# Graph attention, 128 graphs: the output projection one slot later, and the slot loop unrolled

## What was changed

The projection of a graph moves from the end of its context's slot to the next slot, behind the scores and the transposes of the probabilities and ahead of the query and key products. VectorE's residual addition moves in its own slot from ahead of the masks to behind `pt_lo`. The loop of four slots is written out, so every wait is on a constant, and the extra waits of the loop body (`long_met`) are gone.

```diff
-LOOP_FROM, LOOP_TO = RING, GRAPHS - 2 * RING
...
+SLOTS = tuple(Slot(n) for n in range(FIRST, LAST))
...
-            slots(dve, slot, near=range(-1, 9), turns=((2, -2), (2, -1)))
+            for s in SLOTS:
+                slot(s)
...
@@ VectorE @@
             def slot(s):
                 if s.has(0):
                     dve.wait_ge(edges_done, s.at(1))
-                if s.has(-2):
-                    h = s.half(0)
-                    dve.wait_ge(proj_done, s.at(-1))
-                    dve.wait_ge(x_bf_done, s.at(-1))
-                    nc.vector.tensor_tensor(resid[:, h, :], o_ps[:, 0:HID], x_bf[:, (s.j - 2) % RING, :],
-                                            ALU.add).then_inc(resid_done, 1)
-                if s.has(0):
-                    long_met(dve, s, keys_zeroed, 1)
...
                                                 ALU.subtract).then_inc(pt_lo_done[part], 1)
                 if s.has(-2):
                     h = s.half(0)
+                    dve.wait_ge(proj_done, s.at(-1))
+                    dve.wait_ge(x_bf_done, s.at(-1))
+                    nc.vector.tensor_tensor(resid[:, h, :], o_ps[:, 0:HID], x_bf[:, (s.j - 2) % RING, :],
+                                            ALU.add).then_inc(resid_done, 1)
                     dve.wait_ge(resid_done, s.at(-1))
...
@@ TensorE @@
             def projection(s):
-                pe.wait_ge(ctx_lo_done, s.at(0))
-                if s.after(2):
-                    pe.wait_ge(resid_done, s.at(-1))
+                pe.wait_ge(ctx_lo_done, s.at(-1))
+                if s.after(3):
+                    pe.wait_ge(resid_done, s.at(-2))
...
                 if s.has(-1):
                     transposed_probs(s)
+                if s.has(-2):
+                    projection(s)
                 if s.qk():
                     qk_products(s, 0)
                     qk_products(s, 1)
...
                 if s.has(1):
                     values(s)
-                if s.has(-1):
-                    projection(s)
-
-            slots(pe, slot, near=range(-1, 8), turns=((RING, 1),))
+            for s in SLOTS:
+                slot(s)
```

More of the change, by code:

```diff
@@ L31, with __init__ @@
 FIRST, LAST = -5, GRAPHS + 2
-LOOP_FROM, LOOP_TO = RING, GRAPHS - 2 * RING
 QK_CHUNKS = ((("q", 0), ("k", 0), ("q", 1)), (("k", 1), ("q", 2), ("k", 2)))
 class Slot:
-    def __init__(self, n, j, near, turns):
-        self.n, self.j, self.near, self.turns = n, j, near, turns
+    def __init__(self, n):
+        self.n, self.j = n, n % RING
     def at(self, d):
-        return self.n + d if self.near is None else self.near[self.j + d]
+        return self.n + d
     def turn(self, d, ring):
-        if self.turns is None:
-            return 16 * ((self.n + d) // ring) + 16
-        return self.turns[ring, (self.j + d) // ring]
+        return 16 * ((self.n + d) // ring) + 16
     def has(self, d):
-        return self.near is not None or 0 <= self.n + d < GRAPHS
+        return 0 <= self.n + d < GRAPHS
     def after(self, d):
-        return self.near is not None or self.n >= d
+        return self.n >= d
     def qk(self):
-        return self.near is not None or -2 <= self.n < GRAPHS - 2
+        return -2 <= self.n < GRAPHS - 2
     def half(self, d):
@@ L209, in slot @@
                     if s.after(-1):
-                        long_met(sp, s, x_loaded[jx], 16)
                         sp.wait_ge(xt_done, s.at(2))
@@ L215, in slot @@
                     if s.after(0):
-                        long_met(sp, s, adj_loaded[s.j], 16)
                         sp.wait_ge(edges_done, s.at(1))
@@ L219, in slot @@
                 if s.has(-2):
-                    long_met(sp, s, stored[s.half(0)], 16)
                     sp.wait_ge(normed_done, s.at(-1))
                     sp.dma_start(out[s.at(-2)], normed[:, s.half(0), :]).then_inc(stored[s.half(0)], 16)
-            slots(sp, slot, near=range(-2, 9))
+            for s in SLOTS:
+                slot(s)
             for j in range(2):
@@ L246, in slot @@
                     ja = (s.j + 1) % RING
-                    long_met(pool, s, adj_loaded[ja], 16)
                     pool.wait_ge(adj_loaded[ja], s.turn(1, RING))
@@ L254, in slot @@
                     h = s.half(0)
-                    long_met(pool, s, mean_done, 1)
                     pool.wait_ge(mean_done, s.at(-1))
@@ L266, in slot @@
                     nc.gpsimd.tensor_tensor(p, p, r, ALU.mult).then_inc(probs_done, 1)
-            slots(pool, slot, near=range(-1, 6), turns=((RING, 0), (RING, 1)))
+            for s in SLOTS:
+                slot(s)
         @block.scalar
@@ L336, in slot @@
                     nc.scalar.copy(v_hi[:, s.half(1), :], b_ps[:, 0:HID]).then_inc(v_hi_done, 1)
-            slots(act, slot, near=range(0, 9))
+            for s in SLOTS:
+                slot(s)
         @block.vector
```

## What the kernel has to compute

```python
q = _heads(x @ Wq + bq)
k = _heads(x @ Wk + bk)
v = _heads(x @ Wv + bv)
scores = jnp.einsum('bhqd,bhkd->bhqk', q, k) / np.sqrt(64)
probs = jax.nn.softmax(scores + where(adj, 0.0, -9e15), axis=-1)
ctx = jnp.einsum('bhqk,bhkd->bhqd', probs, v)      # heads merged afterwards
x = _layernorm(x + ctx @ Wf + bf)
```

## The kernel as it stood

| what | before |
|---|---|
| median of 3 runs | 1294.64 us (1294.15 to 1295.05) |
| span of the profiled execution | 1292.6 us |
| TensorE matmul busy | 1254.1 us (97%) |
| VectorE busy | 1076.8 us (83%) |
| ScalarE busy | 913.9 us (71%) |
| GpSimd busy | 457.0 us (35%) |
| time for two slots, in the middle | 19.5 us |
| chain that ended last | PE 77%, ACT 14%, DVE 7% |

### Its profile

How to read it: one execution, slowest core, us unless ns; L and a number is a source line. 1 busy time by engine, 2 the same in 40 slices (tenths; PEclk the granted TensorE clock), 3 DMA queues, 4 the chain that set the end, 5 groups by cost and what they waited for, 6 DMA issues and landing times.

```text
span 1292.6 us, 29893 instructions
## 1 busy us (share of the span) xinstructions
PE 1254.1 (97%) x9222; PEld 1208.3 (93%) x9222; DVE 1076.8 (83%) x3539; ACT 913.9 (71%) x2885; POOL 457.0 (35%) x647
## 2 busy tenths in 40 slices
PE   4999999999999999999999999999999999999995
PEld 3999999999999999999999999999999999999994
DVE  5788888888888888888888888888888888888885
ACT  3777677677677777777767767767767777776773
POOL 1233333333333333333333333333333333333332
PEclk9999999999999999999999999999999999999998
DMA  4011111111111111111111111111111111111100
GB/s 125 21 39 46 44 38 42 47 38 38 51 38 38 51 38 38 51 38 38 50 39 38 46 43 38 44 45 38 42 47 38 38 51 38 38 47 42 39 26 25
DMA packets 58258, 55.24 MB, mean 43 GB/s; under 512 B 23808, under 2 KB 58240, under 8 KB 58240
## 3 DMA queue, kind: packets, MB, share of 16 engines
q1 hardware_dynamic: 58240, 55.01, 14.2%
HBM read 29.82 MB, written 25.17 MB: 43 GB/s over the span
## 4 chain that ended last, share of the span: by engine, by line
PE 77%; ACT 14%; DVE 7%; issue 1%; DMA 1%; SPq 0%; POOL 0%; POOLq 0%; ACTq 0%; DVEq 0%
PE o_ps L464 8%; PE pc_ps L489 6%; PE b_ps L466 6%; PE b_ps L465 6%; PE b_ps L464 6%; DVE ctx_lo L437 6%; PE o_ps L466 5%; PE o_ps L465 5%; ACT ctx_hi L324 5%; ACT k_hi L302 5%; ACT probs L286 4%; PE a_ps L464 4%; PE sc_ps L465 4%; PE a_ps L466 4%; PE sc_ps L466 4%; PE sc_ps L464 4%
## 5 line engine op out<-in xcount | busy, mean ns | idle before, releaser
L312 ACT CAST pt_hi<-pc_ps 128x512 fp32r<-128x512 f32 (+1 forms) x256 | 110.1, 483 | 308.9 <-PE pc_ps L489 308.9
L286 ACT ACTIVATE probs<-neg_scores,neg_max 128x128 f32<-128x128 f32 x768 | 302.4, 396 | 7.6 <-DVE neg_max L368 1.0
L266 POOL TENSOR_TENSOR probs<-probs,prob_inv 128x768 f32<-128x768 f32 x128 | 188.4, 1472 | 322.2 <-DVE prob_inv L442 322.2
L368 DVE CUSTOM_DVE_ANT_0 neg_scores<-sc_ps,edge_bias 128x128 f32<-128x128 f32 x768 | 172.5, 287 | 17.0 <-PE sc_ps L466 15.0
L244 POOL TENSOR_TENSOR x_bf<-x_in,out_bias 128x384 f32<-128x384 f32 x128 | 128.7, 1006 | 143.2 <-DVE resid L398 125.7
L437 DVE TENSOR_TENSOR ctx_lo<-pc_ps,ctx_hi 64x384 fp32r<-64x384 f32 x256 | 141.7, 553 | 26.6 <-ACT ctx_hi L324 24.9
L464 PE MATMUL o_ps<-wf_hi,ctx_hi 128*128 128x384 f32 x384 | 143.6, 374 | 9.1 <-DVE ctx_lo L437 5.2
L257 POOL TENSOR_SCALAR var_eps<-mean_var 128x1 f32<-128x1 f32 x128 | 28.4, 222 | 345.2 <-DVE mean_var L424 345.2
L286 ACT ACTIVATION_READ_ACCUMULATOR probs<-neg_scores,neg_max 128x1 f32 x768 | 145.2, 189 | 0.0
L464 PE MATMUL b_ps<-wv_hi,xt_hi 128*128 128x384 f32 x384 | 140.9, 367 | 0.7 <-DVE k_lo L385 0.7
L413 DVE TENSOR_TENSOR pt_lo<-pc_ps,pt_hi 128x512 fp32r<-128x512 f32 (+1 forms) x256 | 130.9, 553 | 0.5 <-ACT pt_hi L312 0.5
(11 more groups left out here) (101 smaller groups left out, 4103.9 us busy)
## 6 DMA issues: line engine op xcount, KB each, us to landing
x_in<-in_x_dram SPq DMA_DIRECT2D x128, 192.0 KB, 2.4
out_dram<-normed SPq DMA_DIRECT2D x128, 192.0 KB, 1.9
adj_in<-in_adj_dram SPq DMA_DIRECT2D x128, 16.0 KB, 2.0
stage_q<-in_L_gnn_Wq_dram SPq DMA_DIRECT2D x1, 576.0 KB, 4.0
stage_k<-in_L_gnn_Wk_dram SPq DMA_DIRECT2D x1, 576.0 KB, 5.1
stage_v<-in_L_gnn_Wv_dram SPq DMA_DIRECT2D x1, 576.0 KB, 6.3
stage_f<-in_L_gnn_Wf_dram SPq DMA_DIRECT2D x1, 576.0 KB, 7.3
bf_row<-in_L_gnn_bf_dram SPq DMA_DIRECT2D x1, 192.0 KB, 7.2
```

Of the source, the lines that this page charges most:

```text
L266: nc.gpsimd.tensor_tensor(p, p, r, ALU.mult).then_inc(probs_done, 1)
L286: last = nc.scalar.activation(probs[:, s.half(0), cols], neg_scores[:, cols], ACT.Exp, scale=-1.0, bias=neg_max[:, s.half(0), h:h + 1], ac ...
L312: nc.scalar.copy(pt_hi[:, cols], pc_ps[:, cols]).then_inc(pt_hi_done[part], 1)
L368: last = nc.vector.tensor_tensor_reduce(out=neg_scores[:, cols], in0=sc_ps[:, cols], in1=edge_bias[:, s.half(0), :], scale=-1.0, scalar=FL ...
```

## A guess before measuring

With the projection no longer as cover, TensorE would wait for `k_lo` and the probabilities. A pair of slots goes from 19.5 to about 21.1 us, about 100 us over 63 pairs: 1392 us, range 1345 to 1420.

## Timing with the edit

Run time went up by 8.6%.

| what | before | after |
|---|---|---|
| median time | 1294.66 us (1294.15 to 1295.05) | 1405.91 us (1405.55 to 1407.99) |
| span of the profiled execution | 1292.6 us | 1404.4 us |
| two slots in the middle | 19.48 us | 21.27 us |
| matmul busy | 1254.1 us (97%) | 1257.7 us (90%) |
| mean granted clock of TensorE | 0.996 of full speed | 0.996 of full speed |

The change makes the kernel slower: ratio 1.0857, 95% interval 1.0843 to 1.0871. The work and the clock are the same, and the difference is waiting.

The account below looks back on a forecast made before the run.

Parts of the forecast that it names:

- The even slot: After an even slot, transposes wait for GpSimd's normalized probabilities until 607.72; next products start near 610.0 instead of 609.31, 0.7 us later.
- The odd slot: After an odd slot, scores wait for the last `k_lo`; next products come 1.2 us later, ScalarE catching up about 0.2 us.
- The stall that was removed: TensorE's projection waits for `ctx_lo` behind the values; the change removes this stall, about 0.3 us a slot.
- the way to 1250 us: Rival: `k_lo` and probabilities come early enough, so only the stall falls away, 0.6 us a pair; 0.05 for faster by over 0.2%.
- Unrolling saves a little: Writing out the slot loop saves a little: the last pairs, unrolled already, took 19.4 us instead of 19.5.

## Afterwards

### Why the prediction was right

**The main cause.** The kernel became slower because the output projection no longer stands ahead of the next graph's scores on TensorE. There it filled 1.66 us (606.00 to 607.66 before) in which ScalarE, VectorE and GpSimd finished the low part of the keys (`k_lo`) and the normalized probabilities. Now TensorE comes to both too early, waits, and does the projection afterwards. With TensorE's order alone put back, and everything else of the change kept, the kernel took 1301.2 us instead of 1405.9. With the projection put between the scores and the transposes it took 1355.7 us, and the wait for the probabilities was gone. The two new waits of TensorE's weight loads are 87.6 us (scores for `k_lo`) and 66.7 us (transposes for the probabilities), against 49.6 us of the old wait that the change takes away.

**The direction and the total.** The prediction was 1392 us, range 1345 to 1420; measured 1405.9. It gave 0.93 to a slowdown. The forecast change was 97 us and the measured one 111 us. Its own terms, 1.6 us a pair over 63 pairs, come to 1395 us and not 1392.

**The even slot.** It was said that the transposes would wait for GpSimd until its end and that the next products would come 0.7 us later. Its terms give 0.64 us, which was rounded up: GpSimd's end at 607.72, transposes of 0.57 us and a projection of 1.66 us make 609.95, against 609.31 before. An even slot went from 9.76 us (599.55 to 609.31 before) to 10.48 us, 0.72 us more. GpSimd's end was placed rightly: 8.17 us after the slot's first product before and 8.12 us after. From the start of the transposes to the next products it took 2.31 us and not the 2.23 us reckoned, which it still took in the odd slot (626.89 to 629.12), where the transposes did not wait. With GpSimd normalizing two of six heads the kernel took 1348.6 us, 57 us less, so this wait was shown and not only seen.

**The odd slot.** It was said that the scores would wait for `k_lo` and the next products come 1.2 us later, less 0.2 us that ScalarE would catch up. From the first products of the odd slot to the end of `k_lo` it took 7.57 us before and 7.35 us after, so 0.22 us were caught up. Scores, transposes and projection behind the wait took 3.39 us (625.73 to 629.12) and not 3.31. After the wait the second matmul of the scores started 0.22 us behind the first, where it was 0.11 us before. The odd slot went from 9.72 to 10.80 us, 1.08 us more, where 1.0 was predicted. With half of the last key chunk's low and high part left out as well, the kernel took 1309.5 us, another 39 us less.

**The stall that was removed.** It was said that the projection stalled for about 0.3 us a slot. By the matmuls' starts it was less: 0.40 us instead of 0.17 ahead of the projection of the even slot and 0.34 instead of 0.17 in the odd one, so 0.23 and 0.17 us. (The weight loads stood idle for 0.39 us each, 49.6 us over 127 slots, but partly while matmuls were still running.) The stall was removed as said. It does not enter the forecast, since the new places were reckoned from the operands' times and not from the old stall. It does enter the way to 1250 us, which with 0.40 us a pair would have been near 1263 us.

**Unrolling, the step that was off in size.** "Unrolling saves a little" is right when it is done alone: 1292.1 us against 1296.8, a ratio of 0.9964. That is 4.7 us, or 0.07 us a pair. It was subtracted from the pair as 0.1 us. The middle pair of the unrolled kernel took 19.44 us (605.02 to 624.46) against 19.48, and on the mean from 100 to 1100 us 19.43 against 19.49, so its worth there was 0.04 to 0.07 us. The subtraction carries it over to a kernel whose pair follows the new waits. Whether unrolling saves anything there was not tried, since no run has the new order in the loop. Without that subtraction the prediction's terms give 0.7 + 1.0 = 1.7 us a pair. Measured was 0.72 + 1.08 = 1.80 us in the pair shown and 1.78 us on the mean from 100 to 1100 us, which is 112 us over 63 pairs against 111 measured.

**A term left out.** The prediction gave the new place of VectorE's residual addition no cost. With TensorE's order as before, slots unrolled and the residual addition behind the low part of the transposed probabilities (`pt_lo`), the kernel took 1301.2 us, and with the residual ahead of the masks 1292.1 us on another occasion; by the ratios to the kernel before, beside which each ran, that is 0.7%. Why it costs that was only read from traces: the low part of the context (`ctx_lo`), which VectorE makes later in the same list, is done 0.10 us later in an odd slot, and the projection's loads wait 53.5 us for it instead of 46.2. Whether it costs anything in the changed kernel was not tried. Its trace gives no sign of it: there VectorE waited for ScalarE ahead of `k_lo` (0.18 us) and of `ctx_lo` of the even slot (0.38 us), so its own list was not what came last.

**The other side.** The way to 1250 us was that both operands would come early enough. They did not. The chains start at the second product of the slot, and moving the projection hardly shortened them: from the first product of an even slot to the end of the normalization it took 8.12 us instead of 8.17, and in an odd slot to the end of `k_lo` 7.35 us instead of 7.57, while TensorE, without the projection and its stall ahead of them, came to the scores and the transposes about 1.9 us earlier.

### What to carry to other kernels

A stage that waits a little for its operand may at the same time be the cover for the next two operands. Before work is moved away from a place in an in-order list, take from the trace when every operand behind it becomes ready, and compare that with the new time at which the engine gets there; here about 0.2 us of stall a slot went away, and the even slots became 0.72 us longer and the odd ones 1.08 us. Work with all operands ready belongs ahead of the instruction that would wait: with the projection ahead of the scores the kernel took 1301.2 us, between scores and transposes 1355.7 us, and behind both 1405.9 us. Odd and even slots have to be reckoned apart when they make different things. An engine busy for a third of the time can still be on the chain that sets the end: GpSimd, busy for 33% of the span, gave back 57 us when it normalized two heads of six.

### What the runs showed of the hardware

Unrolling took the instruction queues from 0.22 MB to 1.74 MB. With unrolling alone the kernel was not slower for it but 0.36% faster, and it ran 27,332 instructions instead of 29,893. These are the queues' lines of the kernel after, and they are the same with unrolling alone (packets, MB, share of 16 engines):

```profile
q8 instruction: 74, 1.21, 0.4%
q14 instruction: 65, 0.53, 0.1%
```

With matmul busy down from 97% to 90% of the span and a wait in every slot, TensorE's granted clock in the middle was still full, which is the 2.4 GHz level. This is the answer for the pair of slots from 604.45 us on (us, busy time of PE, PEld, DVE, ACT, POOL, granted clock, DMA share, GB/s):

```profile
604.45:625.72 21.27, 19.46 (x144) 18.94 (x144) 16.87 (x56) 14.45 (x45) 7.14 (x11) 1.00 0.14 40
```

And this is the answer for a pair of slots of the kernel before:

```profile
606.00:625.48 19.48, 19.42 (x144) 18.78 (x144) 16.60 (x56) 14.18 (x46) 7.12 (x10) 1.00 0.15 43
```

The busy time of TensorE is 19.46 us after and was 19.42 us before. So the waits cost their own length and no clock on top. A wait has a small cost beyond its length all the same: the second matmul of the scores that waited started 0.22 us after the first, where the same two were 0.11 or 0.12 us apart before.
